# Score matmuls over 32 rows instead of 16 or 17, and 23 more filler matmuls around the attention of an eight-core decoder

**Trace summary.** How to read it: one execution, slowest core, us unless ns; L and a number is a source line. 1 busy time by engine, 2 the same in 40 slices (tenths; PEclk the granted TensorE clock), 3 DMA queues, 4 the chain that set the end, 5 groups by cost and what they waited for, 6 DMA issues and landing times.

```text
span 192.5 us, 2970 instructions; the slowest of 8 cores (181.6 to 192.5 us)
## 1 busy us (share of the span) xinstructions
PE 162.3 (84%) x1143; PEld 105.5 (55%) x1151; DVE 89.4 (46%) x280; ACT 68.1 (35%) x130; POOL 36.3 (19%) x54
## 2 busy tenths in 40 slices
PE   0579969999967673989998999969988799999990
PEld 0227347777723241723565746535545469999990
DVE  0091397554599869032446423513369541222224
ACT  2167695520003472401132411433113537532320
POOL 8000280134160007500023310500010200000002
PEclk9999996999999999555555555576999999999999
DMA  6999998000000000000000000000000000000000
GB/s 146 237 334 316 340 345 297 20 5 0 0 0 0 0 3 0 0 0 0 0 2 5 0 0 0 3 0 3 0 0 0 0 0 3 2 0 3 0 0 27
DMA packets 2656, 10.08 MB, mean 52 GB/s; under 512 B 433, under 2 KB 1105, under 8 KB 2258
## 3 DMA queue, kind: packets, MB, share of 16 engines
q1 hardware_dynamic: 2498, 9.62, 15.8%
q10 hardware_dynamic: 144, 0.26, 0.5%
HBM read 9.75 MB, written 0.13 MB: 51 GB/s over the span
## 4 chain that ended last, share of the span: by engine, by line
PE 69%; DVE 14%; ACT 6%; issue 4%; DMA 3%; POOL 2%; POOLq 0%; DVEq 0%; ACTq 0%
PE bank L1138 12%; PE bank L1312 8%; PE bank L1294 8%; PE bank L1149 5%; PE bank L1113 5%; PE bank L1182 4%; PE bank L918 3%; DMA w_in<-in_w_in 3%; DVE x L644 3%; POOL rstd L386 2%; PE bank L913 2%; PE bank L988 2%; DVE hid_mem L783 1%; DVE stats L633 1%; PE bank L1143 1%
## 5 line engine op out<-in xcount | busy, mean ns | idle before, releaser
L1138 PE MATMUL bank<-chan_mem 16*128 16x256 f32 (+1 forms) x64 | 29.9, 910 | 0.6 <-DVE smax L815 0.6
L815 DVE CUSTOM_DVE_ANT_0 level_mem<-bank,s_pack_sel 128x256 bf16<-128x256 f32 (+1 forms) x32 | 16.7, 556 | 29.5 <-PE bank L1138 29.5
L386 POOL TENSOR_TENSOR rstd<-var,minus_half 128x2 f32<-128x2 f32 (+1 forms) x12 | 7.5, 624 | 86.0 <-DVE var L638 85.8
L436 ACT ACTIVATE level_mem<-bank 128x512 f32<-128x512 f32 (+2 forms) x30 | 12.7, 436 | 21.7 <-PE bank L1294 17.0
L1312 PEld LDWEIGHTS bank<-experts,level_mem 128*128 128x128 f32 x144 | 18.6, 191 | 1.0 <-ACT level_mem L436 0.2
L1312 PE MATMUL bank<-experts,level_mem 128*128 128x128 f32 x144 | 18.9, 276 | 0.0
L1149 PE MATMUL bank<-conv_mem,chan_mem 17*128 17x192 f32 (+3 forms) x128 | 17.4, 459 | 1.7 <-ACT decay_mem L436 1.1
L1294 PE MATMUL bank<-x5T,experts 128*128 128x256 f32 x72 | 18.5, 382 | 0.0
L913 PE MATMUL bank<-warm 128*128 128x512 bf16 x68 | 17.0, 379 | 1.9 <-DVE bsuf L732 1.4
L436 ACT ACTIVATE decay_mem<-bank 128x896 f32<-128x896 f32 (+1 forms) x12 | 9.2, 820 | 18.6 <-PE bank L1149 17.1
L1149 PEld LDWEIGHTS bank<-conv_mem,chan_mem 17*128 17x128 f32 x128 | 11.7, 287 | 7.0 <-ACT decay_mem L436 5.2
(11 more groups left out here) (235 smaller groups left out, 268.2 us busy)
## 6 DMA issues: line engine op xcount, KB each, us to landing
experts<-in_w SPq DMA_DIRECT2D x3, 1536.0 KB, 20.8
s_pack_ffn<-in_pack_ffn SPq DMA_DIRECT2D x1, 768.0 KB, 8.8
s_pack_cross<-in_pack_cross SPq DMA_DIRECT2D x1, 748.0 KB, 14.0
s_pack_lev<-in_pack_lev SPq DMA_DIRECT2D x1, 576.0 KB, 10.5
s_pack_mem<-in_pack_mem SPq DMA_DIRECT2D x1, 560.0 KB, 12.5
s_pack_att<-in_pack_att SPq DMA_DIRECT2D x1, 512.5 KB, 14.7
s_pack_out<-in_pack_out SPq DMA_DIRECT2D x1, 448.0 KB, 11.3
s_pack_bc<-in_pack_bc SPq DMA_DIRECT2D x1, 320.0 KB, 7.4
```

The costliest lines, as they stand in the source:

```text
L386: pool.tensor_tensor(rstd[:, k - 1, tt], var[:, k - 1, tt], minus_half[:, tt], ALU.pow).then_inc(rstd_ready[k - 1], 1)
L436: return nc.scalar.activation(out_, in_, func, **kw)
L815: V.tensor_tensor_reduce(out=masked_scores[:, p % 4, 0:keys], in0=place_bank(p)[:, 0:keys], in1=tri_q[:, T - keys:], scale=1.0, scalar=NEG ...
L1138: mmul(dst[:, 0:keys], q1[group(i, MROW), g // 2, g % 2, u * P:(u + 1) * P], kT[group(i, MROW), g // 2, 0:keys], start=True, stop=True).th ...
```

**Timings so far.**

- time, median of 3 runs: 195.56 us (195.13 to 199.4)
- time of the profiled execution: 194.31 us
- its span on the slowest core, core 0: 192.5 us
- spans of the eight cores: 181.6 to 192.5 us
- mean granted TensorE clock: 0.897 on core 2, 0.826 to 0.849 on the others
- PE busy, share of core 0's span: 162.3 us, 84%
- DVE / ACT / POOL busy: 89.4 / 68.1 / 36.3 us

**Computes.**

```python
k, q, v = proj(W_key), proj(W_query), proj(W_value)      # b, 16 heads, t, 8
scores = jnp.einsum('bhqd,bhkd->bhqk', q, k) * hd ** (-0.5)
scores = jnp.where(causal, scores, -jnp.inf)
weight = jax.nn.softmax(scores, axis=-1)
out = jnp.einsum('bhqk,bhkd->bhqd', weight, v)
```

**Change tried.** The score matmuls and the turned ones read all 32 rows of their group instead of 16 and 17. Filler matmuls are added at four places: three more ahead of the matmuls of x1; three behind the x3 transposes of each half; two ahead of each filling with maxima; two ahead of the last filling that belongs to a turn of the loop over quads 1 to 3, behind the wait that this filling already had. That is 3 + 6 + 8 + 6 = 23.

```diff
             arrived(pe, "pack_mem")
-            keep_warm(7, 5)
+            keep_warm(10, 5)
...
                     last = turn(bank[3 - half][:, k * P:(k + 1) * P], x3[:, 2 * half + k], ident[:])
                 last.then_inc(x3T_ps, 1)
+                keep_warm(3, 7)
...
-                    mmul(dst[:, 0:keys], q1[group(i, MROW), g // 2, g % 2, u * P:(u + 1) * P],
-                         kT[group(i, MROW), g // 2, 0:keys], start=True, stop=True).then_inc(filled, 1)
+                    mmul(dst[:, 0:keys], q1[group(i, GROUP), g // 2, g % 2, u * P:(u + 1) * P],
+                         kT[group(i, GROUP), g // 2, 0:keys], start=True, stop=True).then_inc(filled, 1)
                 else:
+                    for _ in range(2):
+                        mmul(dst, warm[:, 0:P], warm[:], start=True, stop=True)
                     pe.wait_ge(drained, LAST_SCORES[g] + 1)
...
-                return mmul(bank[4 + i][:, lo:lo + w], kT[group(i, MROW + 1), g // 2, t * P:(t + 1) * P],
-                            q2[group(i, MROW + 1), g, t * OWN:Q], start=True, stop=True)
+                return mmul(bank[4 + i][:, lo:lo + w], kT[group(i, GROUP), g // 2, t * P:(t + 1) * P],
+                            q2[group(i, GROUP), g, t * OWN:Q], start=True, stop=True)
...
                 turned_first(g - 1, 1)
+                pe.wait_ge(drained, first + 6)
+                for _ in range(2):
+                    mmul(place_bank(first + 8), warm[:, 0:P], warm[:], start=True, stop=True)
                 fill(first + 8)
```

**Effect.** The edit saved 6.9% of the run time.

The changed kernel takes 182.01 us (median of four runs, 181.47 to 187.05) against 197.0 for the kernel before on the same chips; the ratio is 0.9308, with a 95% interval of 0.9242 to 0.9375. Measured a second time beside other kernels it was 181.5 us, 0.9213 (0.9176 to 0.925). The ratios leave out executions in which one die ran slower than the other, or which took over 1.5% longer than the fastest of the same kernel. The forecast was 179 us, with 174 to 189 as its range.

What follows compares the result with a forecast made beforehand. The prediction took attention to be bound by PE at half clock. Terms 0.5 + 0.65 - 2.34 - 5.75 - 11.3 + 2.3 - 1.6 = -17.5 took 194.31 to 176.8; 1.25 for the median and 0.9 allowance gave 179 us, range 174 to 189.

Steps and rivals of the forecast that it cites:

- DVE did not become the bound: Attention quads, rival: DVE and ACT work following one another makes a quad 8.3 us, +2.9, 182 us; chance 0.10.
- Rows carry the clock: Attention: doubling the score matmuls' rows, with whole-array work between them, brings PE's clock from 0.50 to 1.00.
- busy time as the sole measure: Attention, rival that rows don't count: scores stay at 0.50, fillers are paid in full, +7.7, 203.3 us; chance 0.11.
- Rows cost nothing as engine time: Score matmuls: 32 rows stream the same columns as before, so the added rows were costed at nothing.
- First drain to quad 0's addition: Start of attention, first drained score to addition of quad 0's maxima: 13.61 us becomes 7.86 at 1.00, -5.75.
- Last x3 transpose to first drain: Entry to attention: 5.20 us becomes 2.86 at 1.00, -2.34, with 0.65 of exposed fillers added.
- the rival of a late clock: Clock falls in x3's wait, rises only at quad 0's maxima (187 us), or falls again each quad; chance 0.12.
- Quad 0's to quad 3's addition: Main attention: 31.00 us becomes 19.7 by ratio 0.635, -11.3; all 14 attention fillers add 2.3.
- The tail: Last weighings, behind the last addition: 3.2 us at 0.50 halve, -1.6, or 0 if the clock falls there.
- The fillers ahead of x1: Three more fillers delay the x1 matmul by 0.65 us; 0.15 of idle absorbs part, cost 0.50.
- The allowance of 0.9 us for one lost stretch: Slowest of eight cores: one more stretch at 0.50 in most executions, up to 1.7 us; 0.9 added.

Runs made afterwards that it cites:

- e2: The changed kernel with scores back to 16 rows and turned scores to 17, all 23 fillers kept: 203.16 us, 1.0352 of the kernel before.
- e6: The changed kernel with 24 rows read instead of 32 in both kinds of score matmul, all fillers kept: median of all twelve executions 202.21 us.
- e4: The changed kernel without the 14 fillers in the quads (eight ahead of the maxima, six at the turns' end): 188.25 us, 0.9561 of the kernel before.
- e10: The changed kernel with x3 fillers moved: five behind the first half, four between the last two tiles, none behind the second half: 179.56 us, 0.9194.
- e8: The changed kernel without the eight fillers ahead of the maxima: 192.99 us, 0.9858 of the kernel before.
- e9: The changed kernel without the six fillers at the end of the turns: 182.96 us, 0.9358 of the kernel before.
- e3: The changed kernel without the six fillers behind the x3 transposes: 190.0 us, 0.9729 of the kernel before.
- v1: e10 with seven fillers ahead of x1, five ahead of the first carried state, nineteen ahead of the quantised input, four and two in the last quad's waits: 179.69 us.
- v2: v1 with five fillers ahead of the second carried state instead of two, and three and one in the last quad's waits: 179.03 us, 0.914.

**Why the prediction was right, and where its steps missed.**

*What bounds the kernel.* Right: PE at the lower clock, and at 1.00 PE is still the busiest in the attention (33.98 us of 37.6, DVE 19.87), so DVE did not become the bound.

*Rows carry the clock.* Right in direction, and now tested from both sides (e2, e6 against the changed kernel). By the Trainium skill's rule (TensorE: Matmul & The Clock Gate, Part 1), that sustained busy work releases the clock, e2 should have done as well as the changed kernel; 98% busy with 16 rows fell and 90% busy with 32 held, so the measurement decides against busy time as the sole measure. What the prediction's sum didn't see is that the rows are not enough: it named the work on the whole array as part of what the change does, but entered the quad's fillers as a price of 2.3 us and gave them no return. Without them the kernel takes 188.25 us. That the forecast stands all the same is luck to this extent: they were in the kernel.

*Rows cost nothing as engine time.* Right: from the first drain to quad 0's addition every core of e4, with 32 rows and no fillers there, takes 7.86 us, as core 2 did with 16 rows before the change.

*First drain to quad 0's addition*, 7.86 us expected, 7.92 measured. Right; the two fillers in this piece cost 0.07.

*Last x3 transpose to first drain*, 3.51 us expected with the exposed fillers. Missed for the slowest core: 3.51 was measured on three cores, 5.19 on core 1. The step that failed is that the fillers keep the clock up through the wait for x3; on five of eight cores it fell all the same. The term was to give 1.7 us net and gave nothing. This is the start of the rival of a late clock; the rest of it, low scores up to quad 0's maxima, did not come. e10 shows that the clock was the cause: with nine fillers inside the two waits it is 2.87 on all cores.

*Quad 0's to quad 3's addition*, 19.7 + 2.3 = 22.0 us expected, 23.38 measured on six cores and 24.8 on cores 3 and 6, which fell in this piece. Two terms mis-sized: the quads without fillers take 20.38 (ratio 0.657, not the 0.635 read off the start of one quad; the upper bound of 0.75 did not follow from the numbers given for it, (5.38 + 2.92) / 10.6 = 0.78), and twelve fillers cost 3.00 where I had set 2.3 for all 14. An average of 0.25 us is more than the 0.215 of a filler's own columns; e8 and e9 show that it is 0.1 in one place and 0.4 in the other. For the 0.4 I only have an argument: the trace has scores and turned scores of different row groups start 7 ns apart (core 1 at 101.904 and 101.911 us, 256 and 512 columns), so they overlap, and a filler over all rows between them would end that. No run tests it.

*The tail*, -1.6 us expected. On core 1 65.16 us against 65.33, no gain, as the clock fell once more at 120.2; 63.7 on the three cores that held there (cores 3, 4 and 6), the gain expected. The prediction had named this case and set it aside.

*The fillers ahead of x1*, +0.5 expected, 0.23 measured between traces: the x1 matmul is put off by the 0.65 expected, but 0.42 of it, not 0.15, is absorbed by line 1049. The times don't resolve it.

*The allowance of 0.9 us for one lost stretch* was too small: the slowest core lost two, at x3 and in the tail. Adding the misses gives the gap: x3 1.7, quads 1.4, tail 1.4, together 4.5, of which the allowance had covered 0.9. The forecast for the profiled execution, 194.31 - 17.5 + 0.9 = 177.7, was passed by 4.7; the last 1.1 us is the start, 1.6 later than core 0 before where 0.5 was expected. Of that 1.6, some 1.35 stood already at the first of the fillers ahead of x1 (47.63 us, against 46.28 for core 0 before, seven fillers of 0.216 ahead of 47.79), that is ahead of anything that was changed. It is a difference between two cores, one with 6.8 us at 0.50 near 30 us and one with 3.4; whether that is all of it was not tested.

**What to carry to other kernels.**

Look at the granted clock by stretch before believing that a busy TensorE is at its limit, and at all cores, not one: a program whose slowest core counts must hold the clock on every one of them. Where matmuls read few rows, reading the zero padding of the group as well costs no time and counts; put fillers of the whole array into waits that the engine has anyway, since the same filler cost 0.1 us there and 0.4 elsewhere. Test each such piece alone, and the whole without each: here neither half of the change was worth much without the other (0.99 and 1.035 against 0.93).

**What the runs showed of the hardware that I had not expected.**

A level between the two. In e4's profiled execution cores 2 and 3 went through the experts at a clock of 0.81, while cores 0 and 1 of the same die were at 1.00. Core 2 (columns as above), then core 1:

```profile
150.10:184.00 33.90, 31.76 (x184) 29.33 (x183) 8.11 (x29) 10.87 (x17) 1.01 (x2) 0.81 0.01 1
```

```profile
150.00:170.00 20.00, 20.00 (x139) 18.82 (x138) 4.21 (x12) 6.57 (x11) 0.00 (x0) 1.00 0.00 1
```

It cost core 2 about 6 us behind the last quad (72.3 us from quad 3's addition to the end, against 66.2 on core 6, which like it was at 0.50 until the last weighings). The Trainium skill describes such a level (TensorE: Matmul & The Clock Gate, Part 1: 13/16 of full speed for the whole die once three of its cores run dense matmuls); here two cores of the die had it and two had not. In the other profiled executions no core showed it, although all ran the same experts.

The other surprise is how slowly the clock returns. A core of e3 that fell at the wrong moment stayed at 0.50 for 34 us with the same instructions that, on another core of the same execution, held 1.00 nearly throughout. In v1 a core stayed at 0.50 for 20.5 us in which PE was busy all the time. That the same work keeps up either speed, because the array gets through less of it at half speed, is an argument of mine, not shown. What decides on which core the clock falls is not settled here.

Left open: v2 without the fillers at the end of the turns (e9 suggests 2.4 us less on a core that holds the clock; it was not run), whether the scores and the turned scores both need the 32 rows, and the falls near 30 us, ahead of the attention.
